# Softmax attention: when the row maxima of the first group are taken, and the masked columns of the diagonal

## The chip, the cores and the metric

One core of a Trainium2 chip. The metric is the device time of the whole program in microseconds (us); lower is better. Three runs of the kernel before took 1911.39, 1922.25 and 1922.90 us, with a median of 1922.25.

## The reference, cut to what matters

Two layers on x of 2048 tokens and 512 features: `x = layernorm(x + linear_attention(x))`, then `x = layernorm(x + ffn(x))`. The second holds the softmax attention that the change touches, and behind it a mixture of experts. With every row normalised to xn, and in short:

```python
q, k, v = ((xn @ W.T).reshape(b, s, 16, 32).transpose(0, 2, 1, 3) for W in (Wq, Wk, Wv))
attn = jnp.einsum('bhqd,bhkd->bhqk', q, k) / np.sqrt(32)
attn = jnp.where(jnp.tril(jnp.ones((s, s), bool))[None, None], attn, -jnp.inf)
h = jnp.einsum('bhqk,bhkd->bqhd', jax.nn.softmax(attn, axis=-1), v).reshape(b, s, 512)
x = residual + h @ Wo.T
```

So there are 16 heads of 32 features, 2048 queries against 2048 keys, and a query sees the keys up to its own place alone.

## The kernel before, in words

The program runs stage by stage: linear attention, the inputs of the softmax attention (q, k and v, written to DRAM; q and k as a high and a low part each), the softmax attention, the routing, the experts, the last norm. The change is in the softmax attention (`softmax_plan` and `softmax_attention`), and in `masks` of the stage before, which fills the mask tiles.

**Groups, blocks and pairs.** The 16 heads go in four groups of four (HG). A group's queries go in four blocks of 512 (q = 0 to 3), and the keys of a block in pairs of 128-key tiles: pair (q, i) holds the key tiles 2i and 2i + 1 (r = 0, 1), with i from 0 to 2q + 1. That makes 20 pairs a group. The pairs (q, 2q) and (q, 2q + 1) lie on the diagonal; there are eight a group.

**Takes.** Before the exponentials can run, each query needs the maximum of its scores. A "take" is one piece of that first pass: PE multiplies a query tile of 128 with up to 512 keys into one of three PSUM banks `psM` (L1281), and DVE reduces the bank (L1422, or L1418 with the mask on the diagonal). Block q has 16 (q + 1) takes. Then a "turn" transposes the block's negated maxima on PE (L1286), DVE copies them (L1433), and SP sends them in four DMAs into one row of the queries' stacks (L1230), where the scores pick them up. The turn of a block stands three takes into the next block's. With four turns a group has 164 such items.

**Scores.** For each pair, head j and r, a "unit": PE computes the transposed scores of 128 keys against the block's queries (L1298: 97 rows, 512 columns, or 256 in pair (q, 2q + 1), where `span` leaves out the queries that come before all keys of the pair). On the diagonal a second product adds the mask (L1303: 128 columns for r = 0, 256 for r = 1, whose first 128 columns lie wholly above the diagonal). ACT takes the exponential from one of three banks `psS` into `probs` (L1350). For each pair and head POOL adds the two tiles of `probs` into `pair_sum` (L1386). PE multiplies `probs` with v (L1319, four heads side by side in 32 columns each, two instructions per product) and `pair_sum` with ones for the denominators (L1331).

**The order** is written out by `softmax_plan`; every engine walks the same list and takes its own items from it. Per pair there are eight steps, each of some takes and then one score; behind the fourth step stand the add, the value products and the sums of the pair before (these products on PE are the "burst" below). How far the takes have come is a plain formula of the step number n in the group (1 to 160). From the second group on it is `LEAD + ceil(TAKES * n / shares)` = 74 + ceil(164 n / 160): the group before has already done 74 of this group's items. The first group has nobody before it. It issues 20 items, up to and with the turn of block 0, ahead of everything else, and then follows the smaller of that formula and

```python
                to = min(to, ahead + RAMP * n * HG // ORDER.count("takes")) if first else to
```

which is 20 + 2.5 n: about 20 takes a pair until the two formulas meet near n = 37, then 8.2 a pair.

**Queues.** PE works its instructions in order, so a take that waits for a bank of `psM` holds the scores behind it, and the other way round. SP's queue holds the loads of the next group's stacks, the shift's DMAs and the store of the output; at a turn it waits for the shift before it sends. POOL's queue holds the adds and, once a block, the product that ends it (L1394). In the first group the stage starts with loads of v on SP's queue and of the last quarter of the stacks on ACT's.

Of the kernel before, what the change touches and what calls it, by code (L numbers as in the profile page):

```python
# [21 lines left out]
ALU = mybir.AluOpType  # L22
# [8 lines left out]
P = 128  # L31
# [16 lines left out]
QB = 512  # L48
# [6 lines left out]
RAMP = 5  # L55
# [38 lines left out]
class Program:  # L94
# [35 lines left out]
    def place_stacks(self, nc, ctx):  # L130

        with ExitStack() as stacks:
            self.q_st = [self.stacks(nc, stacks, "q0"), None]
            self.k_st = [self.stacks(nc, stacks, "k0"), None]
        self.place_after_stacks(nc, ctx)
        self.sa_ident = ctx.enter_context(nc.sbuf_tensor("sa_ident", [P, P], F32))
        self.ident16 = ctx.enter_context(nc.sbuf_tensor("ident16", [P, P], BF16))
        self.mask16 = ctx.enter_context(nc.sbuf_tensor("mask16", [P, QB], BF16))
        self.maskT16 = ctx.enter_context(nc.sbuf_tensor("maskT16", [P, 2 * P], BF16))
        self.stack_loaded = [[[self.semaphore(nc, f"stack_loaded{b}{c}{j}") for j in range(HG)] for c in range(NQ)] for b in range(2)]  # L140
        self.first_loaded = [[self.semaphore(nc, f"first_loaded0{j}") for j in range(HG)]]
        self.first_loaded += [[self.semaphore(nc, f"first_loaded{c}")] * HG for c in range(1, NQ)]
# [637 lines left out]
def softmax_inputs(nc, g):  # L780
# [4 lines left out]
    with ctx:  # L785
# [64 lines left out]
        with nc.Block() as block:  # L850
# [149 lines left out]
            def _(dve):  # L1000
# [28 lines left out]
                def masks():  # L1029
                    nc.vector.memset(g.maskT16[:, 0:P], MASKED).then_inc(masks_ready, 1)  # L1030
                    nc.vector.tensor_copy(g.sa_ident[:], ident[:]).then_inc(masks_ready, 1)
                    nc.vector.tensor_copy(g.ident16[:], ident[:]).then_inc(masks_ready, 1)
                    dve.wait_ge(masks_loaded, 32)
                    nc.vector.memset(g.mask16[:, 0:QB - P], 0.0).then_inc(masks_ready, 1)
                    nc.vector.tensor_copy(g.mask16[:, QB - P:QB], later[:]).then_inc(masks_ready, 1)
                    nc.vector.tensor_copy(g.maskT16[:, P:2 * P], laterT[:]).then_inc(masks_ready, 1)
# [15 lines left out]
                dve.wait_ge(masks_ready, 6)  # L1052


def softmax_plan(first, last):
# [16 lines left out]
    block_takes = next(at for at, item in enumerate(takes) if item[0] == "turn") + 1  # L1072
    pairs = [(q, i) for q in range(NQ) for i in range(2 * q + 2)]
    shares = len(pairs) * ORDER.count("takes")
    ahead = block_takes if first else LEAD
# [3 lines left out]
    for p, (q, i) in enumerate(pairs + [(NQ, 0)] if last else pairs):  # L1079
# [10 lines left out]
        for kind in ORDER:  # L1090
# [12 lines left out]
            elif kind == "takes":  # L1103
                n += 1
                to = LEAD + -(-TAKES * n // shares)
                to = min(to, ahead + RAMP * n * HG // ORDER.count("takes")) if first else to
# [11 lines left out]
def softmax_attention(nc, g):  # L1118
# [6 lines left out]
    with ctx:  # L1125
# [44 lines left out]
        values_done = sem("values_done")  # L1170
        sums_done = sem("sums_done")
# [44 lines left out]
        with nc.Block() as block:  # L1216
# [42 lines left out]
            def _(pe):  # L1259
                def group(n, b, m, plan):  # L1260
                    for item in plan:
# [7 lines left out]
                        if kind == "max":  # L1269
# [10 lines left out]
                            width = min(QB, P * (tile + 1) - p * QB)  # L1280
                            ins = nc.tensor.matmul(bank[:, 0:width], q_st[own][j][0:R, tile * P:(tile + 1) * P],  # L1281
# [5 lines left out]
                        elif kind == "scores":  # L1287
# [9 lines left out]
                            kt = 2 * i + r  # L1297
                            ins = nc.tensor.matmul(slot[:, first:QB], k_st[b][j][0:R + 1, kt * P:(kt + 1) * P],  # L1298
                                                   q_st[b][j][0:R + 1, q * QB + first:(q + 1) * QB], start=True, stop=True)
                            if kt >= TQ * q:  # L1300

                                masked = maskT16[:] if r else maskT16[:, P:2 * P]
                                ins = nc.tensor.matmul(slot[:, first:first + P * (r + 1)], ident16[:], masked,  # L1303
                                                       start=False, stop=True, skip_group_check=True)
                            ins.then_inc(scores_done, 1)
                        elif kind == "values":
                            _, q, i, r = item
                            first = span(q, i)
# [29 lines left out]
            def _(act):  # L1338
                def group(n, b, m, plan):
                    for item in plan:  # L1340
                        if item[0] == "scores":
# [7 lines left out]
                            first = span(q, i)  # L1349
# [24 lines left out]
            def _(pool):  # L1374
                def group(n, b, m, plan):
                    for item in plan:
                        if item[0] == "add":
# [6 lines left out]
                            for j in range(HG):  # L1384
                                reach(pool, probs_ready, n, UNITS, (at * HG + j + 1) * 2)
                                nc.gpsimd.tensor_tensor(pair_sum[i % 2][j][:, first:QB], probs[i % 2][j][:, 0, first:QB],  # L1386
                                                        probs[i % 2][j][:, 1, first:QB], ALU.add).then_inc(sums_ready, 1)
# [952 lines left out]
```

## Time and profile before

| | |
|---|---|
| runs, median (lowest to highest) | 1922.25 us (1911.39 to 1922.90) |
| the profiled execution, its time | 1917.21 us |
| its span in the profile | 1915.4 us |
| granted clock of TensorE, mean | 0.954 |
| PE busy over the span | 1744.5 us (91%) |
| DVE, ACT, POOL busy | 986.1, 753.5, 718.9 us |

Busy time of PE is the union of its instructions, whose ends are modelled; a busy PE isn't PE at its peak. A granted clock of 1.00 is 2.4 GHz, of 0.50 is 1.2 GHz, and a stretch with a value between them has had both. In a row of stretches (windows) stand the stretch in us from the span's start, its length, the busy time with the count of instructions of PE, PE's weight loads (PEld), DVE, ACT and POOL, then the granted clock, the mean busy share of the DMA engines and GB/s. The stretches of pairs are cut at the start of each pair's first exponential. In a row of the timeline stand the start and the length in us, the engine, the line, the operation and how many of it follow one another; such instructions are merged. In a row of groups stand the count, the busy time in us, the mean time of one in ns, and the idle time of the engine just before them with what ended it.

### The profile page before, as it was taken

Reading aid. Unit: us, or ns where it says so; the run is one execution under the profiler, and the core shown is the slowest. Engines: PE = TensorE matmul, PEld = TensorE weight load, DVE = VectorE, ACT = ScalarE, POOL = GpSimd, SP = SyncE. Lnnn points to the kernel's source line nnn. Section 1 sums busy time; section 2 is a strip of 40 time slices with the busy share of each in tenths; the row PEclk is TensorE's granted clock in tenths of the full one; section 3 lists DMA queues with packets and bytes.
Section 4 is the critical chain, followed back from the end, with each engine's and each line's share of the span. In section 5 each row is a group of like instructions: output and inputs, shape, how many; then the busy total and the mean of one; then the engine's idle time right before and its main releaser. Section 6 shows DMA issues by size and latency. Waiting matters only on the chain. (4 is left out here: it accounts for less than half of the span.)

```text
span 1915.4 us, 30654 instructions
## 1 busy us (share of the span) xinstructions
PE 1744.5 (91%) x10240; PEld 1251.9 (65%) x10241; DVE 986.1 (51%) x2149; ACT 753.5 (39%) x1378; POOL 718.9 (38%) x654
## 2 busy tenths in 40 slices
PE   6999996998999999999999686799999999999991
PEld 5888885996544444444444265587877878878780
DVE  5666555223777686686683278424244144241414
ACT  3222323331345655665666443324244144141411
POOL 2512222232247667666667556121222112121210
PEclk9999997998689999999999898899999999999996
DMA  6111112676022222122122075414252452424215
GB/s 221 51 50 47 36 45 91 209 206 185 22 54 58 55 67 64 48 67 69 41 70 80 28 222 154 150 33 161 37 163 36 157 163 40 159 39 153 39 28 187
DMA packets 126916, 181.24 MB, mean 95 GB/s; under 512 B 30714, under 2 KB 64250, under 8 KB 126682
## 3 DMA queue, kind: packets, MB, share of 16 engines
q1 hardware_dynamic: 86944, 100.30, 17.3%
q10 hardware_dynamic: 23994, 53.52, 7.9%
q0 software_dynamic: 15888, 26.31, 7.4%
q8 instruction: 45, 0.74, 0.2%
q14 instruction: 45, 0.37, 0.1%
HBM read 127.97 MB, written 52.09 MB: 94 GB/s over the span
## 5 line engine op out<-in xcount | busy, mean ns | idle before, releaser
L1386 POOL TENSOR_TENSOR sa_pair_sum<-sa_probs 128x512 f32<-128x512 f32 (+1 forms) x320 | 369.2, 1174 | 206.1 <-ACT sa_probs L1350 204.3
L1350 ACT ACTIVATE sa_probs<-sa_psS 128x512 f32<-128x512 f32 (+1 forms) x640 | 324.1, 562 | 269.1 <-PE sa_psS L1298 131.7
L1281 PE MATMUL sa_psM<-stack_k,stack_q 96*128 96x512 f32 (+3 forms) x640 | 277.0, 448 | 19.0 <-DVE sa_piece_max L1422 7.8
L1422 DVE TENSOR_REDUCE sa_piece_max<-sa_psM 128x1 f32<-128x512 f32 x384 | 249.0, 681 | 83.5 <-PE sa_psM L1281 82.8
L1298 PE MATMUL sa_psS<-stack_q,stack_k 97*128 97x512 f32 (+1 forms) x640 | 249.9, 399 | 10.8 <-DMA stack_q<-sa_shift 6.6
L1281 PEld LDWEIGHTS sa_psM<-stack_k,stack_q 96*128 96x128 f32 x640 | 128.3, 203 | 130.9 <-DVE sa_piece_max L1422 53.2
L2192 DVE TENSOR_TENSOR ex_inner<-ex_gate,ex_psU 128x512 f32<-128x512 f32 x72 | 49.2, 687 | 221.8 <-PE ex_psU L214 219.4
L1991 POOL DMA_INDIRECT ex_share<-shares_dram,ex_done_ids x35 | 34.6, 988 | 311.4 <-DMA ex_done_ids<-ids_dram 304.0
L1319 PE MATMUL sa_psO<-sa_probs,sa_v 128*32 128x512 f32 (+1 forms) x1280 | 147.7, 581 | 3.2 <-ACT sa_values L1364 2.7
L1298 PEld LDWEIGHTS sa_psS<-stack_q,stack_k 97*128 97x128 f32 x640 | 123.9, 194 | 39.7 <-ACT sa_probs L1350 16.5
L1418 DVE CUSTOM_DVE_ANT_0 sa_masked<-sa_psM,mask 128x128 bf16<-128x128 f32 (+3 forms) x256 | 121.1, 480 | 53.6 <-PE sa_psM L1281 50.3
L2196 DVE TENSOR_TENSOR ex_innerT_lo<-ex_psT,ex_innerT_hi 128x512 fp32r<-128x512 f32 x72 | 46.3, 685 | 186.6 <-ACT ex_innerT_hi L2116 186.6
L212 PE MATMUL ex_psG<-ex_lo_g,ex_xT_hi 128*128 128x512 f32 x288 | 116.7, 405 | 7.8 <-DVE ex_xT_lo L2177 5.7
L2063 PE MATMUL ex_psY<-ex_lo_d,ex_innerT_hi 128*128 128x512 f32 x288 | 116.0, 403 | 5.8 <-DVE ex_innerT_lo L2196 5.8
L214 PE MATMUL ex_psG<-ex_hi_g,ex_xT_lo 128*128 128x512 f32 x288 | 113.0, 392 | 0.0
L213 PE MATMUL ex_psG<-ex_hi_g,ex_xT_hi 128*128 128x512 f32 x288 | 112.7, 391 | 0.0
L2065 PE MATMUL ex_psY<-ex_hi_d,ex_innerT_lo 128*128 128x512 f32 x288 | 112.6, 391 | 0.0
L2064 PE MATMUL ex_psY<-ex_hi_d,ex_innerT_hi 128*128 128x512 f32 x288 | 112.3, 390 | 0.0
L214 PE MATMUL ex_psU<-ex_hi_u,ex_xT_lo 128*128 128x512 f32 x288 | 112.2, 390 | 0.0
L212 PE MATMUL ex_psU<-ex_lo_u,ex_xT_hi 128*128 128x512 f32 x288 | 112.0, 389 | 0.0
L213 PE MATMUL ex_psU<-ex_hi_u,ex_xT_hi 128*128 128x512 f32 x288 | 112.0, 389 | 0.0
L1997 POOL DMA_INDIRECT x_dram<-ex_y,ex_done_ids x35 | 56.6, 1617 | 112.8 <-ACT ex_y L2131 109.7
(255 smaller groups left out, 3485.7 us busy)
## 6 DMA issues: line engine op xcount, KB each, us to landing
raw_g<-L_ffn_WgT_in ACTq DMA_DIRECT2D x7, 2048.0 KB
raw_u<-L_ffn_WuT_in ACTq DMA_DIRECT2D x7, 2048.0 KB
raw_d<-L_ffn_WdT_in ACTq DMA_DIRECT2D x7, 2048.0 KB
stack_k<-k_hi_dram SPq DMA_DIRECT2D x48, 128.0 KB
stack_q<-q_hi_dram SPq DMA_DIRECT2D x96, 64.0 KB
la_x<-L_attn_x_in SPq DMA_DIRECT2D x16, 256.0 KB, 2.7
la_x_res<-L_attn_x_in SPq DMA_DIRECT2D x16, 256.0 KB, 2.8
x_dram<-la_x SPq DMA_DIRECT2D x16, 256.0 KB, 2.0
```

The lines of the kernel that those rows point to most:

```text
L212: pe.matmul(out, lhs_hi[k], rhs_lo[k], start=(k == 0), stop=False)
L213: pe.matmul(out, lhs_hi[k], rhs_hi[k], start=False, stop=False)
L214: ins = pe.matmul(out, lhs_lo[k], rhs_hi[k], start=False, stop=(k == n - 1))
L1281: ins = nc.tensor.matmul(bank[:, 0:width], q_st[own][j][0:R, tile * P:(tile + 1) * P], k_st[own][j][0:R, p * QB:p * QB + width], start=Tru ...
L1298: ins = nc.tensor.matmul(slot[:, first:QB], k_st[b][j][0:R + 1, kt * P:(kt + 1) * P], q_st[b][j][0:R + 1, q * QB + first:(q + 1) * QB], st ...
L1319: ins = nc.tensor.matmul(psO[j * D:(j + 1) * D, first:QB], v[own][:, 2 * i + r, j * D:(j + 1) * D], probs[i % 2][j][:, r, first:QB], start ...
L1350: nc.scalar.activation(probs[i % 2][j][:, r, first:QB], psS[u % NB][:, first:QB], ACT.Exp, scale=SCALE).then_inc(probs_ready, 1)
L1386: nc.gpsimd.tensor_tensor(pair_sum[i % 2][j][:, first:QB], probs[i % 2][j][:, 0, first:QB], probs[i % 2][j][:, 1, first:QB], ALU.add).then ...
L1418: nc.vector.tensor_tensor_reduce(masked[at % 2][:, 0:width], psM[at % TAKES % NB][:, 0:width], mask16[:, QB - width:QB], 1.0, -3.0e38, ALU ...
L1422: nc.vector.reduce_max(piece_max[:, j, t, p:p + 1], psM[at % TAKES % NB][:, 0:width], AX_X).then_inc(max_taken, 1)
L2063: nc.tensor.matmul(psY[:], innerT_hi[c][:, k, :], down_lo[:, n, :], start=(n == 0), stop=False)
L2065: ins = nc.tensor.matmul(psY[:], innerT_lo[c][:, k, :], down_hi[:, n, :], start=False, stop=(n == FC * KT - 1))
```

## The change

Four edits go together.

- The first group issues 26 items ahead (6 more, MARGIN) and then spreads the takes by block: over the steps of block q it moves evenly from six items past the turn of q to six items past the turn of q + 1. Over the steps of block 3 the old formula holds.
- Among the first 20 items of the first group, before each that is a take, PE gets one more product into the same bank, of the identity with the 512 columns of the mask tile (128 rows, bfloat16): a filler. The take that follows overwrites it.
- On the diagonal, for r = 1, scores, mask, exponential and value products leave out the first 128 columns. The mask product is then 128 columns wide for both r, and `maskT16` loses its half of constants.
- In those pairs POOL no longer adds the first 128 columns but copies them from r = 0, waits for that copy, and adds the rest.

```diff
-RAMP = 5
+MARGIN = 6
+PADDED = 20
...
-                    nc.vector.memset(g.maskT16[:, 0:P], MASKED).then_inc(masks_ready, 1)
...
-    block_takes = next(at for at, item in enumerate(takes) if item[0] == "turn") + 1
+    turned = [at + 1 for at, item in enumerate(takes) if item[0] == "turn"]
...
-    ahead = block_takes if first else LEAD
+    ahead = turned[0] + MARGIN if first else LEAD
...
-                to = min(to, ahead + RAMP * n * HG // ORDER.count("takes")) if first else to
+                if first:
+                    share = ORDER.count("takes")
+                    step, steps = i * share + (n - 1) % share + 1, (2 * q + 2) * share
+                    to = min(to, turned[q] + MARGIN + (turned[q + 1] - turned[q]) * step // steps) if q + 1 < NQ else to
...
+                            if isinstance(n, int) and n == 0 and at < PADDED:
+
+                                nc.tensor.matmul(bank[:, 0:QB], ident16[:], mask16[:], start=True, stop=True)
...
+                            if kt >= TQ * q:
+                                first += P * r
...
-                                masked = maskT16[:] if r else maskT16[:, P:2 * P]
-                                ins = nc.tensor.matmul(slot[:, first:first + P * (r + 1)], ident16[:], masked,
+                                ins = nc.tensor.matmul(slot[:, first:first + P], ident16[:], maskT16[:],
...
-                            first = span(q, i)
+                            first = span(q, i) + P * r * (i >= 2 * (q % NQ))
...
-                            first = span(q, i)
+                            first = span(q, i) + P * r * (i >= 2 * q)
...
-                                nc.gpsimd.tensor_tensor(pair_sum[i % 2][j][:, first:QB], probs[i % 2][j][:, 0, first:QB],
-                                                        probs[i % 2][j][:, 1, first:QB], ALU.add).then_inc(sums_ready, 1)
+                                if i == 2 * (q % NQ) or i == 2 * (q % NQ) + 1:
+                                    alone = slice(first, first + P)
+                                    nc.gpsimd.tensor_copy(pair_sum[i % 2][j][:, alone], probs[i % 2][j][:, 0, alone]).then_inc(copied, 1)
+                                    reach(pool, copied, n, 2 * NQ * HG, (2 * q + i - 2 * (q % NQ)) * HG + j + 1)
+                                    both = first + P
+                                else:
+                                    both = first
+                                nc.gpsimd.tensor_tensor(pair_sum[i % 2][j][:, both:QB], probs[i % 2][j][:, 0, both:QB],
+                                                        probs[i % 2][j][:, 1, both:QB], ALU.add).then_inc(sums_ready, 1)
```

The `turned` list holds the place behind each turn: 20, 53, 102, 164 and on. The first `first = span(...) + ...` is that of the value products, the second that of the exponentials.

## Rows read from the trace of the kernel before

**Rows 1.** Windows, lead-in, first, third group: length; busy PE, PEld, DVE, ACT, POOL; clock.

```profile
463.39:481.71 18.32, 11.03 (x25) 6.20 (x26) 10.80 (x45) 1.28 (x2) 7.00 (x4) 0.53 0.53 139
481.71:661.66 179.95, 171.14 (x900) 85.92 (x899) 129.69 (x337) 85.18 (x167) 95.74 (x83) 0.88 0.20 49
804.99:948.16 143.17, 138.26 (x869) 68.51 (x868) 103.59 (x261) 84.28 (x169) 96.73 (x84) 0.99 0.23 57
```

**Rows 2.** Windows, first group: pairs (0,0), (0,1), then q = 1, q = 2.

```profile
481.71:494.41 12.70, 12.70 (x38) 8.41 (x37) 10.73 (x32) 4.78 (x9) 4.32 (x4) 0.50 0.02 7
494.41:509.21 14.80, 14.09 (x60) 7.04 (x59) 10.48 (x29) 3.07 (x8) 3.61 (x5) 0.75 0.01 2
509.21:562.31 53.10, 48.52 (x209) 22.82 (x208) 38.86 (x93) 18.15 (x34) 18.72 (x18) 0.78 0.25 58
562.31:605.04 42.73, 41.19 (x259) 20.35 (x257) 30.63 (x77) 25.46 (x50) 29.14 (x25) 1.00 0.16 42
```

**Rows 3.** Windows, third group: q = 1, pairs (3,6) and (3,7).

```profile
818.04:847.46 29.42, 28.00 (x179) 14.17 (x179) 23.52 (x52) 16.96 (x36) 20.44 (x19) 1.00 0.32 86
933.44:940.88 7.44, 7.44 (x52) 3.37 (x50) 4.88 (x13) 4.48 (x10) 5.13 (x5) 1.00 0.33 82
940.88:948.16 7.28, 7.28 (x50) 3.59 (x49) 4.79 (x13) 3.04 (x10) 4.47 (x6) 1.00 0.00 0
```

**Rows 4.** Windows: from the first score to the clock's rise.

```profile
480.78:501.91 21.13, 21.13 (x68) 12.80 (x72) 15.91 (x46) 6.31 (x12) 6.51 (x6) 0.50 0.02 7
```

**Rows 5.** Timeline, PE, third group, pairs (1,2), (1,3): start us, length us, instruction.

```profile
837.34 0.23 PE L1303 MATMUL sa_psS<-maskT,ident 128*128 128x128 bf16 x1
...
837.70 0.40 PE L1298 MATMUL sa_psS<-stack_q,stack_k 97*128 97x512 f32 x1
837.94 0.28 PE L1303 MATMUL sa_psS<-maskT,ident 128*128 128x256 bf16 x1
...
838.30 0.40 PE L1298 MATMUL sa_psS<-stack_q,stack_k 97*128 97x512 f32 x1
...
839.72 0.28 PE L1298 MATMUL sa_psS<-stack_q,stack_k 97*128 97x256 f32 x1
839.85 0.23 PE L1303 MATMUL sa_psS<-maskT,ident 128*128 128x128 bf16 x1
```

**Rows 6.** Timeline of PE, third group: value and sum products, wide and narrow.

```profile
848.81 1.07 PE L1319 MATMUL sa_psO<-sa_probs,sa_v 128*32 128x256 f32 x16
...
941.99 1.92 PE L1319 MATMUL sa_psO<-sa_probs,sa_v 128*32 128x512 f32 x16
943.73 1.04 PE L1331 MATMUL sa_psD<-sa_pair_sum,sa_ones 128*32 128x512 f32 x8
```

**Rows 7.** Groups, DVE, third group: count, busy us, mean ns, idle before.

```profile
L1444 DVE RECIPROCAL sa_inv<-sa_den 128x128 f32<-128x128 f32 x16 | 15.1, 947 | 3.1 <-ACT sa_den L1365 3.1
```

**Rows 8.** Waits of PE around the first scores; total us, times, longest.

```profile
PE sa_psS L1298 <- DMA stack_q<-sa_shift: 6.6, 1, 6.6
```

**Rows 9.** Timeline, first group: turn of q = 1 to its first score.

```profile
503.81 0.27 PE L1286 MATMUL sa_psM<-sa_ident,sa_neg_max 128*16 128x128 f32 x1
...
504.88 2.42 SPq L1230 DMA_DIRECT2D stack_q<-sa_shift  x4
...
508.69 0.40 PE L1298 MATMUL sa_psS<-stack_q,stack_k 97*128 97x512 f32 x1
```

**Rows 10.** Groups by line and shape, POOL, whole span.

```profile
L1386 POOL TENSOR_TENSOR sa_pair_sum<-sa_probs 128x512 f32<-128x512 f32 x256 | 323.0, 1284 | 149.8 <-ACT sa_probs L1350 148.8 <-issue 0.3
...
L758 POOL TENSOR_TENSOR la_sq_sum<-la_sq_half 128x128 f32<-128x128 f32 x16 | 7.3, 458 | 1.3
```

**Rows 11.** Timeline of POOL, third group: last add of pair (3,6).

```profile
941.23 1.29 POOL L1386 TENSOR_TENSOR sa_pair_sum<-sa_probs 128x512 f32<-128x512 f32 x1
```

**Rows 12.** Windows: pair (3,2) in the first and in the third group.

```profile
617.55:625.75 8.20, 7.63 (x42) 3.60 (x43) 6.16 (x19) 4.60 (x10) 6.59 (x6) 1.00 0.61 148
902.38:912.22 9.84, 9.28 (x42) 3.82 (x43) 6.15 (x19) 4.49 (x9) 6.54 (x6) 0.83 0.53 141
```

More of the change, by code:

```diff
@@ L138, in place_stacks @@
         self.mask16 = ctx.enter_context(nc.sbuf_tensor("mask16", [P, QB], BF16))
-        self.maskT16 = ctx.enter_context(nc.sbuf_tensor("maskT16", [P, 2 * P], BF16))
+        self.maskT16 = ctx.enter_context(nc.sbuf_tensor("maskT16", [P, P], BF16))
         self.stack_loaded = [[[self.semaphore(nc, f"stack_loaded{b}{c}{j}") for j in range(HG)] for c in range(NQ)] for b in range(2)]
@@ L1035, in masks @@
                     nc.vector.tensor_copy(g.mask16[:, QB - P:QB], later[:]).then_inc(masks_ready, 1)
-                    nc.vector.tensor_copy(g.maskT16[:, P:2 * P], laterT[:]).then_inc(masks_ready, 1)
+                    nc.vector.tensor_copy(g.maskT16[:], laterT[:]).then_inc(masks_ready, 1)
                 def step(c, b, more):
@@ L1051, in _ @@
                 run(dve, front, step)
-                dve.wait_ge(masks_ready, 6)
+                dve.wait_ge(masks_ready, 5)
 def softmax_plan(first, last):
@@ L1170, in softmax_attention @@
         values_done = sem("values_done")
+        copied = sem("copied")
         sums_done = sem("sums_done")
```

## The prediction, made before the change was run

> **What bounds the kernel now.** Only the softmax-attention stage is touched, so I first cut its time at the stretches of its four groups. The third group, which stands for the steady state, takes 143.17 us; the first takes 179.95 us and has 18.32 us of lead-in ahead of its first exponential [rows 1]. That is some 37 us above a steady group, and this excess is what the first half of the change can draw on. Next I cut the first group by its pairs: (0,0) and (0,1) take 27.5 us, the four pairs of q = 1 take 53.10 us at a granted clock of 0.78 with DVE busy 38.86 us, the six of q = 2 take 42.73 us at 1.00 [rows 2]. The same four pairs of q = 1 take 29.42 us in the third group, at 1.00 [rows 3]. So the early pairs of the first group suffer twice: they carry 20 takes a pair instead of 8.2, which DVE must reduce one by one, and they run largely at the lower of TensorE's two clocks (1.2 instead of 2.4 GHz).
>
> The clock needs a look of its own. From 480.78 to 501.91 us PE is busy for all of 21.13 us, with takes, scores and masks, and the granted clock stays at 0.50 throughout [rows 4]. Being busy didn't bring it back here.
>
> In a steady diagonal pair PE itself is the pace. From mask to mask with a score and a take between, the step is 0.60 us (837.34 to 837.94) [rows 5]; eight steps and one burst of value and sum products (941.99 to 944.77, 2.78 us [rows 6]) make 7.6 us, and pair (3,6) takes 7.44 [rows 3]. Pair (3,7), with 256-column scores, has shorter steps and still takes 7.28 us: there DVE (8.2 takes of 0.54 us, 4.4 us) and the burst, in which it starves, set the time.
>
> **Part one: the takes by need.** By the plan's formula the takes issued by the end of step 16, 48 and 96 were 60, 124 and 173, and become 59, 108 and 170; both plans have 174 one step later and 238 at the end. Ahead of the first score stand 28 takes instead of 22. A take costs DVE (103.59 - 15.1) / 164 = 0.54 us [rows 1, 7], and PE 0.24 us at the upper clock (a 512-column score, 837.70 to 837.94, streams the same columns) [rows 5], twice that at the lower.
> - Lead-in. The six takes that move forward (3.2 us of DVE) lie in the 6.6 us that PE waits for the shift's DMA [rows 8]: free. The 19 fillers (the twentieth place is a turn, which gets none) stand ahead of their takes on PE. At 0.24 to 0.48 us each they are 4.6 to 9.1 us, in a stretch of which PE is busy 11.03 of 18.32 us [rows 1]. At the upper clock they fit between DVE's takes; at the lower PE becomes the pace and the turn, the four DMAs behind it on SP's queue and the first score come later. From 0 to +5; I take +1, since part of that delay eats the DMA wait.
> - (0,0), (0,1). Up to step 12, 22 takes instead of 28 follow the first score: 6 x 0.48 = 2.9 us at the lower clock. The last four steps don't shrink: the turn for q = 1 is still in step 14, and from a turn to the first score that uses it the trace has 4.88 us (503.81 to 508.69), for the DVE copy and four DMA issues [rows 9]. -3 (ends -2 and -5).
> - q = 1. 49 takes instead of 64. DVE then needs 49 x 0.54 + 4 reciprocals of 0.95 = 30.3 us; the bursts in these pairs (that of (0,1) at half width, 1.4, and three of 2.78: 9.7 us) add between 3.5, if the three banks in front of DVE are full when a burst begins (1.6 us of work each time), and 9.7. So 33.8 to 40.0; I take 37, which leaves room for the turn of q = 2: it now comes 4 steps ahead of its scores, where 4.88 us are needed. 53.1 - 37 = -16 (ends -13 and -19).
> - q = 2 has 62 takes instead of 49: 13 more, at 0.24 (PE) to 0.54 us (DVE) 3 to 7; these pairs now keep both engines near full, so +4.5. The three takes that q = 3 gets more: +1.
>
> **Part two: the masked columns.** 32 diagonal pairs, in each of which 4 units lose 128 columns.
> - Values: sixteen products last 1.92 us at 512 columns, 1.07 at 256 [rows 6]. Of the difference, 128 columns of the second key tile alone are a quarter, 0.21 a pair, and the burst is in series with everything: 32 x 0.21 = -6.8.
> - Scores: 0.24 us to the mask at 512 columns, 0.13 at 256 [rows 5]: 0.055 for 128. In the 16 pairs that PE paces, 16 x 4 x 0.055 = -3.5; in the 16 narrower ones 0, DVE covering it (all 32: -7).
> - Mask: from the mask's start to the next score it is 0.36 us behind a mask of 128 columns (837.34 to 837.70) and 0.36 behind one of 256 (837.94 to 838.30) [rows 5]. So halving it is worth 0; if the 0.05 us by which its own duration falls (0.28 to 0.23) counted, -6.4.
> - The exponentials shrink too, at no gain, as ACT is busy only 84.28 of a group's 143.17 us [rows 1].
> - POOL. An add of 512 columns is 1.284 us, of 128 0.458 with 0.08 idle ahead where it reads POOL's own result [rows 10]; so 384 columns are about 1.01, and the unit becomes copy + 0.08 + 1.01. No copy is in the trace: between 0.18 (the add's fixed part) and 0.46 us. A pair's four units grow by 0 to 1.1 us; at the middle price, 0.32, by 0.5. Queued behind the new wait are the add and, at a group's turn, the output product; PE's sums wait for them. The cover: in pair (3,6) the last add ends at 942.52, the sums start at 943.73 [rows 6, 11], 1.21 us, of which the shorter PE work takes 0.44. At the middle price nothing shows; at the dear end, with no more cover in the other 31 pairs, 0.33 x 32 = 11 us. I take 0.3.
>
> The Trainium skill (GPSIMD Engine Reference, Performance versus the Vector engine) has a one-input loop stream at about one element a cycle of 1.2 GHz, an estimate of 0.11 us plus the fixed part, 0.29; by it the cover holds.
>
> Sum: +1 - 3 - 16 + 4.5 + 1 - 10 = -22.5. The profiled execution took 1917.2 us, 5 less than the median of the runs shown (1922.25) and inside their spread: **1895 us**. Adding all good ends gives -40, all bad ones +2.
>
> **Rivals.**
> - *The fillers keep the clock up into the first scores.* For it: they give PE steady work from the stage's start. Against: behind them lies most of the 6.6 us wait [rows 8], after which [rows 4] shows 21 us without recovery. If it went so, 480.78 to 501.91 would go at DVE's pace (15.91 us busy less 8 takes, 11.6): 9.5 us instead of my 3, and no delay: 1888. The Trainium skill (TensorE: Matmul & The Clock Gate, The HAM clock gate) says that sustained activity releases the throttle, and by that rule this is the case to expect; the trace does not agree, with its 21.13 busy us at 0.50.
> - *q = 1 stays at the lower clock.* Its takes thin out, yet PE at half speed sets the pace; only the 15 takes at 0.54, 8 us, are gained: 1903.
> - *The narrowing buys nothing*, DVE pacing all diagonals and POOL just late: 1905.
> - *Slower: diagonals lose the clock.* PE's work there gets lighter. The trace has such a fall in a steady group: pair (3,2) of the third takes 9.84 us at 0.83, against 8.20 at 1.00 in the first [rows 12], 1.64 us. Two falls in each of 16 diagonal stretches would cost 52: 1947. It decides from 14 falls on (22.5 / 1.64). Against it: the diagonal pairs stand at 1.00 [rows 3].
>
> **Numbers.** Forecast 0.50 (its own range 1884 to 1904), clock held 0.14, q = 1 slow 0.18, narrowing idle 0.11, slower 0.07. The range from 1880 to 1914 leaves out the last case and the sum of the best ends. A measurement of this kernel can tell about 1% (19 us) from no change: below 1903 against the median. Faster 0.62 (most of the forecast, the first rival, halves of the next two), same 0.31, slower 0.07.
>
> **What would show it.** First group near 164 us; q = 1 near 37 us at a clock above 0.9; q = 2 longer by some 4; third group near 140.5; pair (3,6) 0.4 shorter; mask to next score still 0.36; sums not waiting for POOL longer than 0.3 us. The clock at 0.50 when the first scores start is expected; at 1.00 the first rival holds. It is wrong if DVE idles in q = 1 while PE is at 0.50, or if the steady groups don't shrink.

## The result, and the profile after

The changed kernel took 1904.76 us (median; 1901.05 to 1911.83), the kernel before, run beside it, 1922.24 (1911.39 to 1924.71): a ratio of 0.9938, with an interval of 0.9916 to 0.9961. That is 0.6% faster where 1.4% was forecast (1895 us): inside the range from 1880 to 1914, well short of the number. The profiled execution took 1901.05 us against the 1917.21 of the profile before, 16.2 us less; the softmax stage has 15.1 of them (621.3 to 606.2 us from its first take to its last exponential), and the other 1.1 lie outside this stage.

Windows of the changed kernel, columns as in [rows 1]: lead-in, then the four blocks q = 0 to 3 of the first group, then the three other groups.

```profile
461.66:481.01 19.35, 14.53 (x49) 6.94 (x51) 13.92 (x55) 1.29 (x2) 6.96 (x4) 0.77 0.56 131
481.01:504.02 23.01, 21.81 (x88) 13.12 (x88) 17.92 (x49) 6.99 (x17) 8.12 (x16) 0.65 0.02 5
504.02:545.14 41.12, 38.98 (x194) 19.33 (x194) 30.69 (x72) 17.07 (x34) 19.45 (x25) 0.83 0.16 36
545.14:599.57 54.43, 51.08 (x274) 24.56 (x274) 38.67 (x96) 26.24 (x51) 29.63 (x33) 0.92 0.23 61
599.57:655.35 55.78, 53.76 (x341) 27.40 (x341) 38.91 (x112) 32.94 (x67) 39.28 (x41) 1.00 0.30 70
655.35:794.15 138.80, 133.01 (x870) 68.34 (x868) 103.50 (x261) 80.31 (x169) 96.97 (x117) 1.00 0.25 62
794.15:934.39 140.24, 134.60 (x870) 68.49 (x868) 103.45 (x261) 80.30 (x168) 96.87 (x117) 0.99 0.22 59
934.39:1067.86 133.47, 124.52 (x798) 57.91 (x796) 69.83 (x140) 80.35 (x172) 97.45 (x114) 1.00 0.17 56
```

The second and the last group of the kernel before, which stand beside the third of [rows 1]:

```profile
661.66:804.99 143.33, 138.27 (x869) 68.74 (x868) 103.63 (x261) 84.02 (x169) 96.84 (x84) 0.99 0.22 60
948.16:1084.65 136.49, 128.69 (x797) 58.11 (x796) 70.47 (x140) 84.43 (x172) 97.66 (x83) 1.00 0.17 55
```

Against [rows 1] and [rows 2] the places where the time went are plain. The forecast's 10 us for the masked columns are spread here evenly over the 32 diagonal pairs, 0.31 each, two to a block:

| stretch | forecast | measured |
|---|---|---|
| lead-in | +1 | +1.0 |
| q = 0 | -3.6 | -4.5 |
| q = 1 | -16.6 | -12.0 |
| q = 2 | +3.9 | +11.7 |
| q = 3 | +0.4 | -0.8 |
| other three groups | -7.5 | -10.5 |
| sum | -22.4 | -15.1 |

So two stretches missed, q = 1 by 4.6 and q = 2 by 7.8 us, and both run below a clock of 1.00: 0.83 where more than 0.9 was expected, and 0.92 where [rows 2] had 1.00. The rest came out as forecast or better.

### The profile page after: what moved, and what is told of

It is laid out like the page before. It is cut to its first block and busy times, and to the rows that moved or that the text cites. A ratio compares the mean times of both kernels' runs of the same rounds, so it can differ in the third digit from the quotient of the medians.

```text
span 1899.3 us, 30818 instructions
## 1 busy us (share of the span) xinstructions
PE 1728.3 (91%) x10258; PEld 1249.5 (66%) x10260; DVE 985.1 (52%) x2148; ACT 739.4 (39%) x1378; POOL 719.7 (38%) x782
## 5 line engine op out<-in xcount | busy, mean ns | idle before, releaser
L1358 ACT ACTIVATE sa_probs<-sa_psS 128x512 f32<-128x512 f32 (+3 forms) x640 | 310.5, 541 | 267.1 <-PE sa_psS L1311 127.8
L1401 POOL TENSOR_TENSOR sa_pair_sum<-sa_probs 128x512 f32<-128x512 f32 (+2 forms) x320 | 336.0, 1063 | 97.2 <-ACT sa_probs L1358 86.0
L1307 PE MATMUL sa_psS<-stack_q,stack_k 97*128 97x512 f32 (+3 forms) x640 | 242.2, 387 | 9.3 <-ACT sa_probs L1358 4.1
L1327 PE MATMUL sa_psO<-sa_probs,sa_v 128*32 128x512 f32 (+3 forms) x1280 | 139.5, 555 | 3.2 <-ACT sa_values L1372 2.8
```

The costliest lines, as they stand in the source:

```text
L1327: ins = nc.tensor.matmul(psO[j * D:(j + 1) * D, first:QB], v[own][:, 2 * i + r, j * D:(j + 1) * D], probs[i % 2][j][:, r, first:QB], start ...
L1358: nc.scalar.activation(probs[i % 2][j][:, r, first:QB], psS[u % NB][:, first:QB], ACT.Exp, scale=SCALE).then_inc(probs_ready, 1)
L1401: nc.gpsimd.tensor_tensor(pair_sum[i % 2][j][:, both:QB], probs[i % 2][j][:, 0, both:QB], probs[i % 2][j][:, 1, both:QB], ALU.add).then_in ...
```

## The experiments

### The lead by need alone

The whole change without the masked columns: the second product is again 256 columns wide, the values and exponentials take all columns, POOL adds 512 columns; the plan and the 19 fillers stay (PADDED is 20, and the twentieth place is a turn, which gets none).

> The lead by need with its 20 fillers alone, masked columns as before. Theory A: q = 1 shrinks by 10 to 13 us, q = 2 grows by as much, (0,0) and (0,1) give 3; first group 176 to 179, lead-in 1 to 2 longer, time 0 to 4 us below the kernel before, ratio 0.998 to 1.000. Theory B: first group 170 or less, 8 us or more below, ratio under 0.996.

Measured: 1917.22 us (1912.65 to 1920.28), ratio 0.9992 (0.9975 to 1.0008). Windows of its first group, q = 0 to 2:

```profile
482.08:506.89 24.81, 23.69 (x89) 13.07 (x89) 18.09 (x49) 7.84 (x16) 7.97 (x8) 0.63 0.01 3
506.89:544.29 37.40, 35.29 (x195) 17.25 (x194) 30.65 (x72) 18.03 (x34) 19.38 (x17) 0.95 0.16 40
544.29:601.32 57.03, 53.73 (x274) 24.98 (x273) 38.58 (x96) 26.99 (x50) 29.56 (x25) 0.88 0.22 63
```

Here q = 1 gave 15.7 of the forecast 16 us (53.10 to 37.40) at a clock of 0.95, and q = 2 took 14.3 of them back at 0.88. Theory A's total came, with a first group of 177.7 us, though both halves of the trade are larger than it had them. By itself the lead by need is worth nothing that can be measured. From these rows alone I took it for a trade without profit: a moved take costs in its new place what it cost in the old.

### The masked columns alone

The other half: old plan, no fillers, the masked columns left out and POOL copying.

> The masked columns and POOL's copies alone, with the old order of takes and no fillers. Theory A (takes moved from q = 1 to q = 2 cost there what they save here, so nearly all of the change's gain is the masked columns): the three later groups are as short as with the whole change (about 139, 139 to 140 and 133.5 us), the first group is 176 to 178, and the time is 11 to 14 us below the kernel before, ratio 0.993 to 0.995. Theory B (the lead carries about half): 6 to 9 us below, ratio 0.9955 to 0.997, with the later groups near 141.

Measured: 1910.71 us (1906.37 to 1913.66), ratio 0.9958 (0.9944 to 0.9972). Windows: its first group by blocks, then the other groups.

```profile
481.59:508.18 26.59, 25.81 (x96) 15.71 (x96) 21.46 (x61) 7.00 (x17) 8.12 (x16) 0.63 0.01 4
508.18:560.16 51.98, 47.79 (x209) 23.46 (x208) 38.62 (x92) 17.29 (x34) 18.89 (x24) 0.75 0.22 59
560.16:602.04 41.88, 40.23 (x258) 20.20 (x257) 30.47 (x77) 24.21 (x51) 29.01 (x33) 1.00 0.14 41
602.04:657.70 55.66, 53.62 (x341) 27.33 (x341) 38.86 (x111) 32.94 (x66) 39.93 (x43) 1.00 0.28 70
657.70:799.23 141.53, 135.79 (x870) 70.18 (x868) 103.70 (x261) 80.55 (x169) 97.07 (x117) 0.98 0.23 61
799.23:937.83 138.60, 132.97 (x869) 68.20 (x868) 103.49 (x261) 80.41 (x169) 96.93 (x116) 1.00 0.24 59
937.83:1076.16 138.33, 129.36 (x797) 58.86 (x796) 69.79 (x140) 80.41 (x172) 97.36 (x114) 0.96 0.17 54
```

The group that stands at 1.00 shows the gain, 138.60 us; two others gave some of it back at 0.98 and 0.96. So the ratio lands at the near end of theory B's range although the narrowing is worth what theory A gave it: this kernel's groups fell to the lower clock a few times more. The last group shows it best: 138.33 us at 0.96 here, 133.47 at 1.00 in the whole change, with the same work.

### The whole change without the fillers

```diff
-PADDED = 20
+PADDED = 0
```

> The whole change without the 20 fillers. Theory A (the fillers keep the clock up only until the wait for the shift, which takes it away again before the first score): the clock stands at 0.50 at the first score with and without them; the lead-in is 1 to 2 us shorter, the pairs (0,0) and (0,1) stay at 23 us within 0.7, the time is 0 to 2 us below the whole change. Rival (the fillers pay): (0,0) and (0,1) together 2 us or more longer, time 2 to 4 us above the whole change.

Measured: 1904.99 us (1902.34 to 1909.31), ratio 0.9935 (0.9912 to 0.9958), the same as with them. Its block q = 0:

```profile
482.31:505.57 23.26, 22.08 (x88) 13.01 (x88) 17.92 (x49) 7.01 (x17) 8.13 (x16) 0.65 0.02 5
```

The 19 fillers do nothing lasting. With them the clock comes up within the lead-in (0.77 on the mean of it, where [rows 1] had 0.53), falls again at 475.6 us, and the first scores stand at 0.50 with and without them.

### Fillers all the way

The whole change, with a filler also in front of every further take of the first group, until the end of q = 2. The filler is 256 columns wide behind the first 20.

```diff
+HELD = 170
...
-                            if isinstance(n, int) and n == 0 and at < PADDED:
-                                nc.tensor.matmul(bank[:, 0:QB], ident16[:], mask16[:], start=True, stop=True)
+                            if isinstance(n, int) and n == 0 and at < HELD:
+                                pad = QB if at < PADDED else QB // 2
+                                nc.tensor.matmul(bank[:, 0:pad], ident16[:], mask16[:, QB - pad:QB], start=True, stop=True)
```

> The whole change with, besides its 20 fillers, a filler of 256 columns before every further take of the first group's ramp (to item 170). It separates two causes for q = 2, which grew from 42.7 to 54.4 us. Clock (q = 2 lost to the two stretches at 0.50): the clock stands at 1.00 through q = 1 and q = 2, q = 2 takes 46 to 50 us and q = 1 36 to 39, first group 164 to 168, time 6 to 10 us below the whole change. DVE (each take costs DVE's 0.54 us wherever it stands, and turns drain its queue): q = 2 stays above 52 us even at 1.00, and the first group is 172 to 180.

Measured: 1895.27 us (1892.56 to 1896.08), ratio 0.9875 (0.985 to 0.99). The changed kernel with more work in it is 9.5 us faster by the medians. Windows of its first group by blocks, and of its last group:

```profile
482.10:503.12 21.02, 19.84 (x120) 11.54 (x119) 17.40 (x49) 6.98 (x16) 8.14 (x16) 0.88 0.01 3
503.12:539.14 36.02, 34.21 (x243) 17.54 (x242) 30.65 (x72) 17.01 (x34) 19.49 (x25) 1.00 0.15 41
539.14:590.45 51.31, 48.69 (x334) 23.77 (x333) 38.62 (x96) 26.51 (x50) 29.62 (x33) 1.00 0.24 65
590.45:646.23 55.78, 53.77 (x341) 27.41 (x341) 38.94 (x112) 32.93 (x67) 39.27 (x41) 1.00 0.31 70
...
923.53:1063.29 139.76, 130.79 (x798) 59.72 (x796) 69.81 (x140) 80.61 (x172) 97.47 (x115) 0.95 0.17 54
```

q = 1 stands at 1.00 and takes 36.02 us, 5.1 less than in the changed kernel; q = 2 at 1.00 takes 51.31, 3.1 less; q = 0 takes 2.0 less. Nothing but PE work was added, which by itself only takes time, so the gain is put down to the clock. But q = 2 at full clock is still 8.6 us above the 42.73 of [rows 2]: the clock doesn't explain all of that block. The 1895.27 us, so near to the forecast 1895, are therefore not the forecast come true.

### The old lead with fillers all the way, with and without the masked columns

If a moved take costs as much in its new place, holding the clock on the old plan should do as well. Both kernels have the fillers above; the first adds them to the masked columns alone, the second to the kernel before.

> The masked columns are left out as in the change, the first group keeps the lead of the kernel before (74 items ahead of the scores only from the old ramp on), and every take of that ramp has a filler in front of it (512 columns for the first 20, 256 behind them), as in the run of the held clock. Theory A (a take moved from q = 1 to q = 2 costs there what it saved, so the lead by need is worth nothing by itself, and what is worth something is the clock at 1.00): q = 1 comes to 43 to 46 us (the 36.0 of the held run plus 13 takes at 0.6 to 0.7 each), q = 2 to 42 to 43.5, the first group to 163 to 167, and the time to that of the held run with lead by need, 1895 (1893 to 1899), at a clock of 1.00 throughout q = 1. Theory B (with the clock held, the lead by need still gains as the prediction had it, 8 us or more, as q = 1 of the old ramp is bound by VectorE): q = 1 stays at 49 or more, the first group at 170 or more, the time at 1902 or more. A third way: the fillers don't keep the clock in the old ramp; then q = 1 stays at 50 to 53 at a mean clock below 0.85 and the time at 1908 to 1911.

> The kernel before with one thing added: the same fillers in front of every take of the first group; the masked columns are still computed, the lead is the old one. Theory A: the first group falls from 180 to 166 to 171 us (q = 1 from 53 to 44 to 47, q = 2 within 1.5 of 42.7), the other groups stay at 143, and the time is 1904 to 1909, 0.5 to 0.7% below the kernel before: by itself as much as the whole change. Theory B: the first group stays at 174 or more, the time at 1912 or more.

Measured: 1906.29 us (1904.26 to 1907.28), ratio 0.9932 (0.9912 to 0.9953), for the first; 1913.39 (1908.02 to 1917.72), ratio 0.9971 (0.9955 to 0.9988), for the second. First group by blocks of the first:

```profile
481.22:505.72 24.50, 23.26 (x136) 13.09 (x135) 20.95 (x60) 7.00 (x16) 8.16 (x16) 0.90 0.01 4
505.72:554.56 48.84, 42.98 (x271) 20.64 (x270) 38.60 (x93) 17.42 (x34) 18.89 (x24) 0.97 0.25 56
554.56:598.04 43.48, 41.98 (x302) 20.27 (x301) 30.64 (x77) 25.86 (x51) 29.23 (x34) 1.00 0.17 49
598.04:655.35 57.31, 55.30 (x341) 27.57 (x341) 38.86 (x111) 32.94 (x67) 39.93 (x43) 0.97 0.29 68
```

Theory A fell in both. The first group of the first kernel stayed at 174.1 us, where the lead by need with fillers by the same rule has 164.1. Both times are above theory B's bound, and q = 1 of the first is 0.2 short of it. So with these fillers the lead by need does gain up to 10 us, and without them some 2:

| first group, masked columns left out | old lead | lead by need | difference |
|---|---|---|---|
| old lead without fillers, lead by need with the first 19 | 176.1 | 174.3 | -1.8 |
| fillers all the way | 174.1 | 164.1 | -10.0 |

(Without any filler the lead by need had 175.3 us.) On the old plan q = 1 stays at 48.84 us at a clock of 0.97. The rise of the clock from 0.75 gave 3.1 us there (51.98 to 48.84), where the lead by need had 5.1 from 0.83 to 1.00. That the 20 takes a pair set the pace of that block fits this, but no run shows it by itself: PE is busy for 42.98 and DVE for 38.60 of the 48.84 us. The differences between the plans, with the clock held, are -3.5, -12.8, +7.8 and -1.5 us for q = 0 to 3 (the last at 0.97 against 1.00); without, -3.6, -10.9, +12.5 and +0.1. So of the 8.2 us between the two rows of the table, 4.7 lie in q = 2: on the old plan this block stood at 1.00 without fillers, and could only pay for them (41.88 to 43.48 us), while under the lead by need they brought it from 0.92 to 1.00. Another 2.0 lie in q = 1, and 1.6 in q = 3, where the old plan fell to 0.97; without that fall the -10.0 would be some -8.4.

The second kernel also gives the masked columns an undisturbed measure. Its third group, with the masked columns computed:

```profile
799.05:940.49 141.44, 136.54 (x869) 68.35 (x868) 103.59 (x261) 84.26 (x169) 96.86 (x85) 1.00 0.22 58
```

At 1.00 a steady group takes 141.4 us with them and 138.6 without (the row of the masked columns alone): about -2.9, where the sum had -2.5. The 143.17 of [rows 1], at 0.99, is 1.7 us more for the clock alone.

### Fillers in the last group too

The kernel with fillers all the way had 139.76 us in its last group at 0.95. In this one a filler of 256 columns stands in front of every second score of that group as well, from the twelfth pair on, where no takes are left.

> The held run (whole change, a filler in front of every take of the first group) with one thing more: in the last group, where no takes are left (from its twelfth pair on), a filler of 256 columns stands in front of every second score. If the falls of the clock in the last group are what took 133.5 us to 139.8 there in the held run, the last group comes to 133.5 to 136 with at most one stretch at 0.50, and the time to 1889 to 1892. If TensorE's queue is what bounds the last group, 36 fillers at 0.28 us (their mean in the first group) are 10 us at most: the last group stays at 138 or goes to 142 at full clock, the time to 1893 to 1898.

Measured: 1892.21 us (1891.06 to 1896.39), ratio 0.9867 (0.9845 to 0.9889): the fastest kernel of the study, 1.3% below the kernel before. Its last group:

```profile
925.76:1059.44 133.68, 125.88 (x834) 58.78 (x832) 69.81 (x140) 80.46 (x172) 97.41 (x115) 1.00 0.18 56
```

The group is 6.1 us shorter than in the kernel without these 36 fillers, and stands at 1.00. Beside the 133.47 us of the changed kernel, at 1.00 without them, they cost 0.2 us. But a profile is one execution: of the six runs four took 1891.06 to 1892.22 us at a mean clock of 0.967 or 0.968, and two 1895.99 and 1896.39 at 0.966. The gain in the median, 3.1 us, is only half of the 6.1, and the ranges of the two kernels overlap.

### An earlier turn

The last step that could be bettered was the turn. PE's timeline in that kernel's last pair of q = 2, (2,5); behind the length stand the instructions that follow one another, then the idle time before them:

```profile
583.72 0.27 PE L1295 MATMUL sa_psM<-sa_ident,sa_neg_max 128*16 128x128 f32 x1 [1.39 <-DVE sa_neg_max L1447]
...
584.06 1.71 PE L1332 MATMUL sa_psO<-sa_probs,sa_v 128*32 128x512 f32 x16
585.59 1.04 PE L1344 MATMUL sa_psD<-sa_pair_sum,sa_ones 128*32 128x512 f32 x8
```

PE stands 1.39 us for the negated maxima, then does its burst, in which DVE gets no take. The edit lets the takes run 14 instead of 6 items past a turn, from the end of q = 0 on, so that the turn for q = 3 comes in pair (2,4).

```diff
-                    to = min(to, turned[q] + MARGIN + (turned[q + 1] - turned[q]) * step // steps) ...
+                    late = MARGIN + 8 * (q > 0)
+                    to = min(to, turned[q] + late + (turned[q + 1] + MARGIN + 8 - turned[q] - late) * step // steps) ...
```

> The run with fillers in the first and in the last group, with one thing more: in the first group the takes run 14 instead of 6 items past the turn at the end of q = 1 and of q = 2 (and gain these 8 items during q = 0 for q = 1's end, in equal steps), so that the turn comes about a pair earlier, ahead of the last pair's scores. In the run before it TensorE waited 1.4 us at the turn of (2,5) for the negated maxima, and VectorE then stood 2.7 us while TensorE did the values and sums, in a pair of 10.0 us where its neighbours took 8.3. Theory A (the moved takes of q = 2 cost what TensorE and VectorE need for them, 0.6 us each, and the turn's place adds 1 to 2 us per quarter): the last pairs (1,3) and (2,5) fall by 1 us or more each, 8 takes more stand in q = 0 and q = 1 together and 8 fewer in q = 3, and the first group comes to 161 to 163.5 of 164.0, the time to 1889 to 1892. Theory B (the turn's wait stands in any place, since only three takes lie between the last maximum and the turn): a pair of 1.5 us above its neighbours is found earlier in the quarter, the first group stays within 1 us of 164.0 and the time within 1.5 of 1892.2.

Measured: 1896.09 us (1893.16 to 1899.28), ratio 0.9878 (0.9854 to 0.9903). Its blocks q = 0 and q = 2, and its last group:

```profile
482.08:507.51 25.43, 23.33 (x136) 13.23 (x135) 21.26 (x60) 6.99 (x17) 7.60 (x15) 0.90 0.14 29
...
543.86:591.92 48.06, 45.87 (x318) 21.96 (x317) 35.25 (x87) 26.12 (x51) 29.35 (x33) 1.00 0.24 57
...
928.03:1066.30 138.27, 130.37 (x833) 61.30 (x832) 69.96 (x140) 80.62 (x172) 97.46 (x115) 0.96 0.17 54
```

Neither theory: (2,5) fell from 10.0 to 5.9 us, but the first group grew from 164.0 to 167.3, of which 1.7 in q = 3, at 0.97. The eight items that moved into q = 0 cost 4.5 us there (25.43 against 20.89 in the run before), 0.57 each, and q = 2 gave back 3.3, or 0.41 each. The fall of (2,5) doesn't show what the wait was worth, as the pair holds 8 items now and not 14 (it took 5.9 us with 8 items on the old plan with fillers too); and PE still stood 0.84 us for the negated maxima at the turn in (2,4). The last group, with the same fillers as before, stood at 0.96 again. So what those fillers do is not settled by the run before alone.

### Fillers of two other kinds

Is it the fillers' kind that holds the clock, or the work? In the first kernel each filler is the take's own product once more (96 rows, fp32r, and no wider than the take); in the second the bf16 product of the same columns over 96 rows and not 128. The edit of the second, against the kernel with fillers all the way:

```diff
-                                nc.tensor.matmul(bank[:, 0:pad], ident16[:], mask16[:, QB - pad:QB], start=True, stop=True)
+                                nc.tensor.matmul(bank[:, 0:pad], ident16[0:R, :], mask16[0:R, QB - pad:QB], start=True, stop=True)
```

> As the kernel with fillers all the way, but each filler is the take's own product made once more (96 rows, fp32r, the same key and query columns, at most 512 of them for the first 20 takes and 256 behind), in place of the 128-row bf16 product. If any further work on TensorE holds the clock, q = 1 comes to 36 to 38 us and q = 2 to 51 to 53 at 1.00, the first group to 164 to 167, the time to 1895 to 1899. If the kind of product matters, q = 1 stays below a clock of 0.9 and is longer than the changed kernel's 41.1 by what the fillers cost at 0.50 (0.2 us each for some of the 49: 42 to 48), and the time is 1903 to 1916.

> The same fillers as in the kernel with fillers all the way, in bf16 and of the same columns, but over 96 rows of the array and not 128. If the data type or merely more work on TensorE holds the clock, it does what that kernel did: first group 164 to 167 us, q = 1 at 1.00, time 1895 to 1899. If the count of rows decides, it goes like the take made twice: q = 1 below 0.9 and at 41 to 46 us, the time 1902 to 1912.

Measured: 1904.73 us (1900.48 to 1910.79), ratio 0.9931 (0.9904 to 0.9958), for the take made twice; 1902.85 (1900.78 to 1904.15), ratio 0.9919 (0.9892 to 0.9946), for the 96 rows in bf16. By the times both look like the changed kernel, as if the kind decided throughout. The windows say otherwise. Blocks q = 0 and q = 1 of the take made twice:

```profile
484.35:512.67 28.32, 27.66 (x120) 18.72 (x120) 18.58 (x49) 7.00 (x16) 8.10 (x16) 0.62 0.01 1
512.67:549.57 36.90, 35.63 (x242) 21.92 (x242) 30.76 (x73) 17.19 (x35) 19.56 (x25) 1.00 0.14 40
```

And of the 96 rows in bf16:

```profile
485.59:512.24 26.65, 25.71 (x120) 15.06 (x119) 18.49 (x49) 7.00 (x17) 8.11 (x16) 0.64 0.00 1
512.24:548.26 36.02, 34.24 (x243) 17.55 (x242) 30.65 (x72) 17.03 (x35) 19.48 (x25) 1.00 0.19 41
```

Two effects had gone under one name. In q = 1 the clock stands at 1.00, with 36.0 to 36.9 us, under all three kinds of filler, where it was 0.83 without. In q = 0 only the products over 128 rows brought it up early: with them the block takes 21.02 us at 0.88, with either other kind 26.7 to 28.3 at 0.62 to 0.64, longer than the 23.26 without any filler. That loss, a lead-in longer by 1.5 and 3.1 us than with the fillers over 128 rows, and a third group of 141.40 us at 0.98 in both kernels ate what q = 1 and q = 2 gained.

The lead-in says the same. In all seven kernels with fillers over 128 rows the clock came up to 1.00 within it, and in the five without, the two with 96 rows among them, it stayed at 0.50 from some 465 us to the first score. And in q = 0 of the seven kernels without further fillers over 128 rows the clock rose only after the first burst had begun, whose products are over 128 rows too. Here stand the kernel of the 96 rows in bf16 up to the rise, its first burst, and the first burst of the changed kernel, whose clock rose at 496.10 us:

```profile
485.59:504.80 19.21, 19.21 (x78) 11.73 (x81) 13.50 (x36) 5.67 (x12) 6.63 (x12) 0.50 0.00 1
...
502.92 2.66 PE L1329 MATMUL sa_psO<-sa_probs,sa_v 128*32 128x512 f32 x16
...
494.74 2.35 PE L1327 MATMUL sa_psO<-sa_probs,sa_v 128*32 128x512 f32 x16
```

With fillers over 128 rows all the way the rise came at 487.2 us, 7.6 us ahead of that burst. The count of rows isn't the whole of it, though: the masks in the stretches at 0.50 are products over 128 rows as well. And fillers over 128 rows didn't hold the clock everywhere, as q = 1 of the old plan had 0.97 with them.

## Why the prediction missed

**The step that failed is that for q = 2**: "13 more, at 0.24 (PE) to 0.54 us (DVE) 3 to 7; these pairs now keep both engines near full, so +4.5". Measured +11.7 with the masked columns left out, which by themselves took 0.9 us off this block (42.73 to 41.88). It failed in three ways.
- The count. The bound was drawn at the end of step 96, but step 97's takes stand ahead of the first score of q = 3. Counted between the first scores, q = 2 has 65 items instead of 49, 16 more; the three that I gave q = 3 lie here, and its +1 went with them.
- The price. At 1.00 with fillers on both sides the 16 items, with 16 more fillers, cost 7.8 us, 0.49 each: nearer DVE's 0.54 than the middle that I took (0.35). Against the old plan without fillers, also at 1.00, it is 9.4 us (41.88 to 51.31), 0.59 each. The price without fillers at 1.00 was not measured. 13 at 0.49 would be 6.4, inside my ends. Nor is it even: six of the 16 stand in the last pair, (2,5), which grew by 4.1 us (5.9 to 10.0, with fillers on both sides).
- The clock, which the sum kept at the 1.00 of [rows 2]. It fell to 0.92, and holding it gave back 3.1 us, what the fillers cost already taken off. So -0.9, +9.4 and +3.1 us make up the +11.7.

**q = 1**: "so 33.8 to 40.0; I take 37". The mechanism and its size were right at full clock: 36.0 us with the clock held, 37.4 with the lead alone at 0.95. In the changed kernel it was 41.12 at 0.83. The step that failed here is the silent one, that thinner takes bring the clock back: it was 0.83, and the 5.1 us that holding it gave are more than the 4.6 by which the block missed. The rival "q = 1 stays at the lower clock" (45 us in q = 1, 1903 in all) came half true. The measured 1904.76 us lie within 2 us of its time, but that is luck: q = 1 gained 12.0 us where it had 8, and q = 2, on which it had nothing to say, took 7.8 more than forecast. Two stretches of this block in the changed kernel, at the lower and at the upper clock:

```profile
523.40:530.20 6.80, 6.80 (x32) 2.84 (x34) 3.87 (x10) 2.17 (x4) 3.75 (x6) 0.50 0.10 39
530.20:543.90 13.70, 12.86 (x80) 6.31 (x72) 10.53 (x26) 4.60 (x12) 5.12 (x12) 1.00 0.01 2
```

At 0.50 PE finishes 32 instructions in 6.80 us and never stands still; at 1.00 it does 80 in twice the time. DVE starves meanwhile, 3.87 of 6.80 us busy. "It is wrong if DVE idles in q = 1 while PE is at 0.50" was the sign that I had named, and it is what came.

**Lead-in and fillers.** +1 forecast, +1.0 measured, and 18.57 us without fillers in place of 19.35; the first score's wait for the shift fell from the 6.6 us of [rows 8] to 3.4. The rival in which the fillers keep the clock up fell: from the first exponential to 496.10 us the changed kernel reads as [rows 4] did, while the kernel with fillers all the way shows, a little later, the other case.

Changed kernel, first scores:

```profile
481.01:496.10 15.09, 15.09 (x52) 9.48 (x55) 12.93 (x36) 5.66 (x12) 6.63 (x12) 0.50 0.02 8
```

With fillers all the way:

```profile
487.20:503.12 15.92, 14.74 (x102) 8.39 (x101) 13.89 (x40) 5.26 (x13) 6.86 (x14) 1.00 0.00 1
```

The first has PE busy throughout and stays at 0.50; the second has it busy for 93% and stands at 1.00. The Trainium skill (TensorE: Matmul & The Clock Gate, Part 1: The HAM clock gate) lets the clock follow how busy the PE has been recently. Read as the busy time of a profile, these two rows don't agree with it, nor do the equal shares of q = 1 (38.98 of 41.12 us at 0.83, 34.21 of 36.02 at 1.00). For the way up from 0.50 the kind of product counted, as the fillers over 96 rows in bf16 show: 128 rows against 96, with type and columns equal, is the one difference between that kernel and the one with fillers all the way.

**q = 0**: -3 (with -0.6 for the masked columns) against -4.5, inside the ends.

**The masked columns.** -10 forecast. At 1.00 a steady group lost some 2.9 us instead of 2.5. The first group, fillers all the way on the old plan, lost 1.7 (175.8 to 174.1), 10.4 in all; but the second of these has the fall to 0.97 in its q = 3, worth some 1.6 us (57.31 against 55.66 in the masked columns alone). Without it the four groups come to 12. The table's -10.5 for three groups holds a fall of the clock besides, which the kernel before had in its second group and the changed one had not. Windows of the third group, q = 1, (3,6) and (3,7), against [rows 3]:

```profile
806.71:835.45 28.74, 27.15 (x179) 14.20 (x179) 23.55 (x52) 16.04 (x34) 20.66 (x27) 1.00 0.33 87
920.50:927.57 7.07, 7.07 (x51) 3.35 (x50) 4.75 (x13) 4.09 (x9) 5.11 (x8) 1.00 0.33 91
927.57:934.39 6.82, 6.75 (x51) 3.58 (x49) 4.70 (x13) 2.57 (x9) 4.51 (x11) 1.00 0.00 0
```

(3,6) is 0.37 shorter, where 0.4 was expected. (3,7) lost 0.46, not the 0.2 of the values alone: I had its scores covered by DVE, and by this they weren't: 0.21 for the values and 4 x 0.055 for the scores make 0.43. PE's timeline confirms that halving the mask is worth nothing; from the first mask to the score behind the take it is 0.36 us, as in [rows 5], and the score of 384 columns has 0.18 to its mask, where one of 512 has 0.24:

```profile
920.06 0.23 PE L1311 MATMUL sa_psS<-maskT,ident 128*128 128x128 bf16 x1
...
920.42 0.34 PE L1307 MATMUL sa_psS<-stack_q,stack_k 97*128 97x384 f32 x1
920.60 0.23 PE L1311 MATMUL sa_psS<-maskT,ident 128*128 128x128 bf16 x1
...
920.95 0.40 PE L1307 MATMUL sa_psS<-stack_q,stack_k 97*128 97x512 f32 x1
921.19 0.23 PE L1311 MATMUL sa_psS<-maskT,ident 128*128 128x128 bf16 x1
```

**POOL.** Groups by shape, second and third group of the changed kernel, columns as in [rows 7]:

```profile
L1401 POOL TENSOR_TENSOR sa_pair_sum<-sa_probs 128x384 f32<-128x384 f32 x32 | 32.1, 1003 | 2.6
L1396 POOL COPY sa_pair_sum<-sa_probs 128x128 f32<-128x128 f32 x64 | 18.5, 290 | 31.6 <-ACT sa_probs L1358 31.2
```

The copy takes 0.29 us, the wait behind it 0.08 (2.6 / 32), the add 1.00: 1.37 in place of 1.28 us. PE's sums waited for POOL no longer than 0.3 us in these two groups, and 4.1 us in all, where the kernel before had 4.7 us in 16 waits:

```profile
PEld sa_psD L1339 <- POOL sa_pair_sum L1401: 4.1, 14, 0.3
```

So a copy is 0.29 us, between my ends of 0.18 and 0.46. The estimate from the page of the Trainium skill named in the prediction (GPSIMD Engine Reference, Performance versus the Vector engine), 0.29, agrees with the trace.

**The slower rival**, diagonals that lose the clock, didn't come in the changed kernel: one steady group at 0.99, the others at 1.00. The runs with the masked columns left out do show some of it: last groups of 138 to 140 us at 0.95 or 0.96 in four profiles, 133.4 to 133.7 in five. That is 5 to 6 us, not the 52 of that rival. Each of these is one execution of its kernel, and what decides between the two stays open.

## What to carry to other kernels

When work is moved out of a stretch, price its stay in the new place with room up to the dearer of the two engines that it needs (0.49 us a take here, fillers on both sides, where PE alone needs 0.24 and DVE 0.54), count it up to the first instruction that waits for it, and ask at which clock both stretches will run afterwards: a better order that leaves TensorE at the lower clock may return almost nothing. Where a stretch falls to the lower clock, extra products that nobody reads can be worth more than the reordering itself (here those over 128 rows raised the clock in q = 0, and those over 96 didn't), and an edit that fails alone should be tried together with them. Here the reordering was worth 1 to 2 us of the first group without further fillers and 8 to 10 with them.

## What the runs showed of the hardware

- A higher busy share of PE did not mean a higher clock: 15.09 of 15.09 us at 0.50, and 14.74 of 15.92 us at 1.00 with a product over 128 rows in front of every take.
- Raising and holding the clock were two things: fillers over 96 rows in bf16 left q = 0 at 0.64 (26.65 us) where those over 128 gave 0.88 (21.02), yet both held q = 1 at 1.00 and 36.02 us. In the changed kernel, without fillers in that block, the clock rose at 496.10 us, behind the start of the first value products at 494.74.
- The same work of the last group took 133.5 us at 1.00 and 138 to 140 at 0.95 or 0.96, in profiles of kernels that do not differ in that group.
